# Every engine's list of steps in a cross-attention and FFN kernel of two layers written flat, in a new order

## The edit

Instructions, tiles and waits of each step stay the same. The loops are gone, and every engine's list is written out step by step in another order. In the head, the sync queue issues the load of the rows ahead of that of the output weights; ScalarE's queue issues the FFN weights directly behind the key and value weights and the rest of the turned rows two steps later; GpSimd clears the key tiles first and the value tiles later; VectorE takes the statistics first; the second query projection stands ahead of the keys of batch 1. From there on the steps of a batch no longer stand at fixed distances. Cut, with the indent taken off:

```diff
     load_ones()
-    load_wo()
     load_x()
     send_kf(1, 0, 2)
+    load_wo()
     send_k0(0, 0, 0, 4)
     send_k0(0, 2, 0, 4)
     send_k0(0, 1, 0, 4)
     send_shift(1)
+    send_shift(2)
     send_k0(1, 0, 0, 4)
+    send_shift(3)
     send_k0(1, 2, 0, 4)
-    send_shift(2)
     send_k0(1, 1, 0, 4)
-    send_shift(3)
+    send_shift(4)
     send_k1(0, 0)
+    send_shift(5)
     send_k1(0, 1)
-    send_shift(4)
-    load_ffn1()
-    send_shift(5)
     send_k1(0, 2)
+    send_k1(1, 0)
     send_shift(6)
-    send_k1(1, 0)
     send_k1(1, 1)
     send_shift(7)
+    load_ffn1()
...
-    zero_vx()
+    zero_kbd(0)
     center()
     rstd(0)
+    identities()
     rstd(1)
-    identities()
+    zero_vx()
     spread_kp(3)
-    zero_kbd(0)
     hi_q(1)
     split_q(1)
     zero_kbd(1)
...
-    for t in SECOND:
-        at(rstd1, t - 16, n=B)
-        at(hi_xn, t - 16, n=B)
-    for t in LAST:
-        at(rstd1, t - 16, n=B)
-        at(add_bias1, t - 17, n=B)
-        at(hi_xn, t - 16, n=B)
-        at(part_odd, t - 17, n=B)
+    add_bias1(1)
+    rstd1(1)
+    hi_xn(0)
+    hi_xn(1)
+    rstd1(2)
+    part_odd(0)
+    add_bias1(2)
+    rstd1(3)
+    hi_xn(2)
+    part_odd(1)
...
     load_wv()
+    load_ffn0()
     hi_kf(0, 0)
+    load_xt()
+    center_copy(0)
     hi_kf(0, 1)
-    load_ffn0()
     hi_kf(0, 2)
+    hi_kf(0, 3)
     spread_ka(1)
-    center_copy(0)
-    hi_kf(0, 3)
     hi_kf(1, 0)
     hi_kf(1, 1)
+    copy_qsa(0)
     hi_kf(1, 2)
-    copy_qsa(0)
     hi_kf(1, 3)
-    load_xt()
+    send_kf(1, 2, 4)
     hi_k(0, 0)
-    send_kf(1, 2, 4)
+    copy_qsa(1)
+    shift_first()
+    load_bias()
     copy_v(0)
-    load_bias()
-    copy_qsa(1)
+    exp(0, 0)
+    exp(0, 1)
     center_copy(1)
     scale_weights()
-    shift_first()
-    exp(0, 0)
+    exp(0, 2)
+    copy_v(1)
+    exp(0, 3)
...
-    for t in MAIN:
-        at(copy_ot, t + 3)
-        at(exp, t + 4, 1)
-        at(copy_hqt, t + 1, n=B)
-        at(copy_v, t + 4, n=B)
-        at(tanh, t + 2, n=B)
-        at(copy_up, t + 2, n=B)
-        at(exp, t + 4, 2)
-        at(exp, t + 4, 3)
-        at(copy_x1, t, n=B)
-        at(copy_ov, t + 4)
-        at(copy_qsa, t + 7)
-        at(send_odd, t - 9, n=B)
-        at(copy_xnt1, t - 10, n=B)
-        at(exp, t + 5, 0)
-        at(scale_h, t + 2, n=B)
-        at(copy_xqt, t + 3, n=B)
-    for t in SECOND:
-        at(copy_ot, t + 3)
-        at(exp, t + 4, 1)
-        at(exp, t + 4, 2)
-        at(exp, t + 4, 3)
-        at(copy_ov, t + 4)
-        at(send_odd, t - 9, n=B)
-        at(copy_xnt1, t - 10, n=B)
-        at(gelu, t - 12, n=B)
-    for t in LAST:
-        at(copy_xnt1, t - 10, n=B)
-        at(gelu, t - 12, n=B)
+    copy_ot(4)
+    exp(5, 1)
+    copy_hqt(2)
+    tanh(3)
+    copy_up(3)
+    exp(5, 2)
+    copy_v(5)
+    exp(5, 3)
...
+    stats(0)
+    scale_bq(0)
+    stats(1)
     lo_kf(0, 0)
     lo_kf(0, 1)
-    stats(0)
-    stats(1)
     lo_kf(0, 2)
-    scale_bq(0)
-    spread_kd(0)
     scale_q(0)
     lo_kf(0, 3)
     hi_qv(0)
+    spread_bv()
     split_qv(0)
+    scale_q(1)
+    spread_kd(0)
+    spread_kd(2)
     lo_kf(1, 0)
-    spread_kd(2)
     lo_kf(1, 1)
-    spread_bv()
     lo_kf(1, 2)
-    scale_q(1)
     lo_kf(1, 3)
     row_max(0, 0)
     row_max(0, 1)
     weight_means()
-    lo_k(0, 0)
     row_max(0, 2)
-    weight_scales()
     row_max(0, 3)
     stats(2)
+    stats(3)
+    lo_k(0, 0)
     row_max(1, 0)
     row_max(1, 1)
-    stats(3)
-    output_bias()
     scale_q(2)
...
-    for t in MAIN:
-        at(lo_k1, t - 3, n=2)
-        at(row_max, t + 1, 0)
-        at(x_max, t - 2, n=B)
-        at(h_max, t - 3, n=B)
-        at(x_step, t - 2, n=B)
-        at(h_step, t - 3, n=B)
-        at(scale_q, t + 3)
-        at(h_inverse, t - 3, n=B)
-        at(x_inverse, t - 2, n=B)
-        at(divide, t - 1)
-        at(row_max, t + 1, 1)
-        at(h_scale, t - 3, n=B)
-        at(row_max, t + 1, 2)
-        at(row_max, t + 1, 3)
-        at(residual, t - 1)
-        at(x_scales, t - 2, n=B)
-        at(stats_ffn, t - 1, n=B)
-        at(x_up, t - 2, n=B)
-        at(down_residual, t - 3, n=B)
-        at(gate_h, t - 2, n=B)
-        at(copy_shift, t + 1)
-        at(stats, t + 5)
-        at(norm_ffn, t - 1, n=B)
-    for t in SECOND:
-        at(row_max, t + 1, 0)
-        at(row_max, t + 1, 1)
-        at(scale_q, t + 3)
-        at(divide, t - 1)
-        at(outer_weights, t - 16, n=B)
-        at(row_max, t + 1, 2)
-        at(row_max, t + 1, 3)
-        at(lo_xn, t - 13, n=B)
-        at(inner_weights, t - 15, n=B)
-        at(residual, t - 1)
-        at(copy_shift, t + 1)
-        at(stats1, t - 11, n=B)
-        at(norm1, t - 12, n=B)
-    for t in LAST:
-        at(residual1, t - 18, n=B)
-        at(lo_xn, t - 13, n=B)
-        at(inner_weights, t - 15, n=B)
-        at(outer_weights, t - 16, n=B)
-        at(norm1, t - 12, n=B)
-        at(stats1, t - 11, n=B)
+    residual(2)
+    x_up(1)
+    stats_ffn(2)
+    h_scale(0)
+    gate_h(1)
+    norm_ffn(2)
+    copy_shift(4)
+    x_max(2)
+    down_residual(0)
+    x_step(2)
+    row_max(5, 0)
+    h_max(1)
+    x_scales(2)
+    lo_k1(1)
+    x_inverse(2)
+    x_up(2)
+    h_step(1)
+    row_max(5, 1)
+    scale_q(7)
...
+    divide(12)
+    norm1(1)
+    row_max(15, 2)
+    row_max(15, 3)
+    copy_shift(15)
+    residual(11)
+    stats1(2)
+    lo_xn(1)
+    stats1(3)
+    divide(13)
+    residual(12)
+    norm1(2)
+    inner_weights(0)
+    lo_xn(2)
+    divide(14)
+    norm1(3)
+    residual(13)
+    stats1(4)
+    stats1(5)
+    lo_xn(3)
+    divide(15)
+    norm1(4)
+    outer_weights(0)
+    inner_weights(1)
+    residual(14)
+    outer_weights(1)
+    norm1(5)
+    lo_xn(4)
+    residual(15)
+    stats1(6)
+    inner_weights(2)
+    residual1(0)
+    inner_weights(3)
...
     project_kf(0, 0)
+    center_q(0)
     project_kf(0, 1)
     project_kf(0, 2)
-    warm_up(1, 2)
-    center_q(0)
     project_kf(0, 3)
     project_q(0)
+    warm_up(1, 2)
+    project_q(1)
     project_kf(1, 0)
     project_kf(1, 1)
+    turn_qa(0)
     project_kf(1, 2)
-    turn_qa(0)
-    project_q(1)
     project_kf(1, 3)
     pass_a(0, 0)
     pass_a(0, 1)
     project_k(0, 0)
+    pass_a(0, 2)
+    pass_a(0, 3)
+    turn_qa(1)
     project_v(0)
-    turn_qa(1)
-    pass_a(0, 2)
-    center_q(1)
-    weight_sums()
-    pass_a(0, 3)
+    turn_m(0)
     project_q(2)
-    project_k(0, 1)
     pass_a(1, 0)
     pass_a(1, 1)
...
-    for t in MAIN:
-        at(project_o, t)
-        at(pass_b, t + 1, 2)
-        at(gate_up, t - 1, n=B)
-        at(down, t - 2, n=B)
-        at(turn_m, t + 2)
-        at(project_k1, t - 1, n=2)
-        at(values, t + 1, 0)
-        at(values, t + 1, 1)
-        at(pass_b, t + 1, 3)
-        at(pass_a, t + 3, 0)
-        at(turn_x1, t - 3, n=B)
-        at(pass_a, t + 3, 1)
-        at(values, t + 1, 2)
-        at(values, t + 1, 3)
-        at(project_q, t + 5)
-        at(turn_qa, t + 4)
-        at(turn_ov, t + 1)
-        at(pass_b, t + 2, 0)
-        at(pass_a, t + 3, 2)
-        at(pass_b, t + 2, 1)
-        at(turn_o, t + 1)
-        at(turn_xq, t, n=B)
-        at(project_v, t + 2, n=B)
-        at(pass_a, t + 3, 3)
-        at(turn_hq, t - 1, n=B)
-    for t in SECOND:
-        at(pass_b, t + 1, 2)
-        at(project_o, t)
-        at(pass_a, t + 3, 0)
-        at(turn_m, t + 2)
-        at(pass_b, t + 1, 3)
-        at(values, t + 1, 0)
-        at(values, t + 1, 1)
-        at(values, t + 1, 2)
-        at(values, t + 1, 3)
-        at(pass_a, t + 3, 1)
-        at(turn_qa, t + 4)
-        at(outer, t - 16, n=B)
-        at(turn_xn1, t - 13, n=B)
-        at(turn_ov, t + 1)
-        at(inner, t - 14, n=B)
-        at(pass_a, t + 3, 2)
-        at(pass_b, t + 2, 0)
-        at(pass_b, t + 2, 1)
-        at(pass_a, t + 3, 3)
-        at(turn_o, t + 1)
-        at(pair_weights, t - 13, n=B)
-    for t in LAST:
-        at(turn_xn1, t - 13, n=B)
-        at(outer, t - 16, n=B)
-        at(inner, t - 14, n=B)
-        at(pair_weights, t - 13, n=B)
+    project_o(1)
+    project_v(2)
+    turn_m(3)
+    gate_up(0)
+    project_k1(0)
+    pass_b(2, 2)
+    pass_b(2, 3)
+    pass_a(4, 0)
+    pass_a(4, 1)
+    turn_qa(5)
+    values(2, 0)
+    values(2, 1)
+    values(2, 2)
+    values(2, 3)
...
+    turn_xn1(0)
+    project_o(12)
+    pass_b(15, 0)
+    pass_b(15, 1)
+    pair_weights(0)
+    turn_ov(14)
+    turn_o(13)
+    pass_b(15, 2)
+    turn_xn1(1)
+    pass_b(15, 3)
+    project_o(13)
+    values(15, 0)
+    values(15, 1)
+    values(15, 2)
+    values(15, 3)
+    turn_xn1(2)
+    turn_o(14)
+    turn_ov(15)
+    inner(0)
+    pair_weights(1)
+    turn_o(15)
+    project_o(14)
+    turn_xn1(3)
+    inner(1)
+    project_o(15)
+    pair_weights(2)
+    outer(0)
+    pair_weights(3)
+    inner(2)
+    turn_xn1(4)
+    outer(1)
+    inner(3)
+    turn_xn1(5)
+    pair_weights(4)
+    outer(2)
+    inner(4)
+    pair_weights(5)
+    turn_xn1(6)
+    outer(3)
+    turn_xn1(7)
+    inner(5)
```

(409 more changed lines are left out.)

364 lines of the change are left out of this document (293 added, 71 removed).

## The program it belongs to

```python
def _layernorm(x, axis=-1, eps=1e-05):
    m = jnp.mean(x, axis=axis, keepdims=True)
    v = jnp.var(x, axis=axis, keepdims=True)
    return (x - m) / jnp.sqrt(v + eps)

# x: 8 x 128 x 128, ctx_1024: 8 x 120 x 128; 16 heads of 8, inner width 512
def _L0_xattn_ref(query, key, value, Wq, bq, Wk, bk, Wv, bv, Wo, bo):
    q = _split_heads(query @ Wq.T + bq)
    k = _split_heads(key @ Wk.T + bk)
    v = _split_heads(value @ Wv.T + bv)
    scores = jnp.einsum('bhqd,bhkd->bhqk', q, k) / np.sqrt(HEAD_DIM)
    scores = jnp.where(causal[None, None], NEG_INF, scores)
    attn = jax.nn.softmax(scores, axis=-1)
    out = jnp.einsum('bhqk,bhkd->bhqd', attn, v)
    out = out.transpose(0, 2, 1, 3).reshape(query.shape[0], q_len, EMBED_DIM)
    return out @ Wo.T + bo

def _L0_ffn_ref(x, w_gate, w_up, w_down):
    # _bitlinear: activations rounded to 8 bits per row, weights to -1, 0, 1
    gate = jax.nn.silu(_bitlinear(x, w_gate))
    up = _bitlinear(x, w_up)
    return _bitlinear(gate * up, w_down)

# _L1_xattn_ref: as _L0_xattn_ref, without the mask

def _L1_ffn_ref(x, W1, b1, W2, b2, scale):
    lt = jax.lax.dynamic_slice_in_dim(x, LORA_TOKEN_INDEX, LORA_DIM, axis=1)
    even = lt[:, ::2, :]
    odd = lt[:, 1::2, :]
    m1 = (even[:, :4, :, None] * odd[:, :4, None, :]).reshape(Bx, Hx, Dx)
    m2 = (even[:, 4:, :, None] * odd[:, 4:, None, :]).reshape(Bx, Dx, Hx)
    h = jnp.einsum('bsd,hd->bsh', x, W1) + scale * jnp.einsum('bsd,bhd->bsh', x, m1) + b1
    h = jax.nn.gelu(h, approximate=False)
    return jnp.einsum('bsh,oh->bso', h, W2) + scale * jnp.einsum('bsh,boh->bso', h, m2) + b2

x = x + _L0_xattn_ref(_layernorm(x), ctx_1024, ctx_1024, ...)
x = x + _L0_ffn_ref(_layernorm(x), ...)
x = x + _L1_xattn_ref(_layernorm(x), ctx_1024, ...)
x = x + _L1_ffn_ref(_layernorm(x), ...)
```

## Baseline

| | |
|---|---|
| time, median of 3 runs | 155.85 us (155.7 to 158.11) |
| the profiled execution | 156.1 us, span 154.3 us |
| PE busy | 135.4 us, 88% of the span |
| VectorE (DVE) busy | 131.7 us, 85% |
| ScalarE (ACT) busy | 102.8 us, 67% |
| GpSimd (POOL) busy | 74.7 us, 48% |
| mean granted TensorE clock | 0.978 of full speed |

### Profiler output for the unedited kernel

How to read it: one execution, slowest core, us unless ns; L and a number is a source line. 1 busy time by engine, 2 the same in 40 slices (tenths; PEclk the granted TensorE clock), 3 DMA queues, 4 the chain that set the end, 5 groups by cost and what they waited for, 6 DMA issues and landing times.

```text
span 154.3 us, 4572 instructions
## 1 busy us (share of the span) xinstructions
PE 135.4 (88%) x1419; PEld 93.4 (61%) x1427; DVE 131.7 (85%) x407; ACT 102.8 (67%) x233; POOL 74.7 (48%) x145
## 2 busy tenths in 40 slices
PE   6639599999999999999979696979999999799992
PEld 2325266666565656767756464656766665577982
DVE  6758979989999999999999999988899957699761
ACT  3424286645959597979788888877677773654650
POOL 8657514924655325654447345443152371777300
PEclk9965999999999999999999999999999999999999
DMA  5994331010000400000010000000000000000031
GB/s 156 233 222 153 102 105 36 20 32 20 11 21 16 138 2 13 8 13 20 11 30 11 20 17 20 15 16 1 1 5 4 6 4 10 5 4 5 9 101 35
DMA packets 7419, 6.37 MB, mean 41 GB/s; under 512 B 3876, under 2 KB 6500, under 8 KB 7396
## 3 DMA queue, kind: packets, MB, share of 16 engines
q1 hardware_dynamic: 6060, 3.96, 10.2%
q10 hardware_dynamic: 1336, 2.13, 4.5%
HBM read 4.01 MB, written 0.52 MB: 29 GB/s over the span
## 4 chain that ended last, share of the span: by engine, by line
PE 53%; DVE 17%; issue 13%; ACT 6%; DMA 6%; ACTq 2%; POOL 1%; SPq 1%; DVEq 0%; another core or an unknown queue 0%; POOLq 0%
PE psO L1499 7%; PE psB L1482 6%; DMA ki<-k_in 6%; PE psX L1588 5%; PE psA L1462 5%; DVE mxn L1031 5%; PE psB L1579 4%; PE psA L1460 4%; PE psB L1478 3%; PE psX L1384 2%; PE psK L1507 2%; PE psO L1355 2%; ACT th L754 2%; PE psX L1519 2%; PE psX L1513 2%
## 5 line engine op out<-in xcount | busy, mean ns | idle before, releaser
L1031 DVE TENSOR_REDUCE mxn<-psA 128x4 f16<-128x480 f32 x64 | 40.8, 653 | 1.9 <-PE psA L1462 0.9
L727 ACT ACTIVATE pt<-psB 120x512 f32<-120x512 f32 x64 | 37.1, 598 | 6.0 <-PE psB L1482 5.1
L1482 PEld LDWEIGHTS psB<-qs,kbd 100*120 100x120 f16 x256 | 22.6, 133 | 5.8 <-issue 0.8
L1482 PE MATMUL psB<-qs,kbd 100*120 100x128 f16 x256 | 24.7, 220 | 0.2
L1462 PE MATMUL psA<-kbd,qs 100*128 100x480 f16 x64 | 23.7, 375 | 1.3 <-DVE mxn L1031 0.6
L1499 PE MATMUL psO<-pt,vx 120*18 120x128 f32 x512 | 19.9, 276 | 0.0
L424 POOL TENSOR_TENSOR rs<-ve,mhalf 128x1 f32<-128x1 f32 x24 | 13.2, 553 | 5.5 <-DVE ve L937 5.4
L1499 PEld LDWEIGHTS psO<-pt,vx 120*18 120x18 f32 x512 | 11.0, 97 | 8.0 <-issue 3.3
L413 POOL CAST qx<-qf 128x256 f16<-128x256 f32 x15 | 5.9, 395 | 18.7 <-DVE qf L1022 18.7
L1478 PE MATMUL psB<-ci,ibf 120*120 120x512 bf16 x32 | 12.6, 394 | 0.2 <-ACT qs L708 0.2
L733 ACT COPY ov<-psO 128x256 f32<-128x256 f32 x16 | 6.0, 372 | 9.9 <-PE psO L1499 9.9
(11 more groups left out here) (158 smaller groups left out, 317.7 us busy)
## 6 DMA issues: line engine op xcount, KB each, us to landing
wf<-w_ffn ACTq DMA_DIRECT2D x1, 768.0 KB, 10.4
kbd<-kh SPq DMA_DIRECT2D x32, 15.0 KB
wf<-w_ffn SPq DMA_DIRECT2D x1, 512.0 KB, 3.8
ev<-xhl SPq DMA_DIRECT2D x32, 1.5 KB
out<-x SPq DMA_DIRECT2D x8, 64.0 KB, 1.6
ki<-k_in SPq DMA_DIRECT2D x1, 420.0 KB, 8.6
x<-x_in SPq DMA_DIRECT2D x1, 384.0 KB, 12.0
qi<-q_in ACTq DMA_DIRECT2D x1, 384.0 KB, 3.1
```

Of the source, the lines that this page charges most:

```text
L727: act.activation(pt[:, u % PR, :], psB[0:KK, u % 2, :], ACT.Exp).then_inc(s_exp, 1)
L1031: dve.tensor_reduce(mxn[:, j % 2, g:H:G], psA[:, u % 2, 0:PER * KK].rearrange("p (i k) -> p i k", i=PER), AX.X, ALU.max, negate=True).then ...
L1482: mm = pe.matmul(psB[0:KK, u % 2, i * 128:(i + 1) * 128], kbd[:, i, g, b, :], qs[0:KP, j % QS, g, :], start=ly == 1, stop=True, skip_group ...
```

## Measured

Faster: a run takes 4.9% less time than it did.

The kernel with the new lists takes 149.43 us (median of 4 runs, 147.55 to 149.84) against 155.96 us before, a ratio of 0.951 with a 95% interval of 0.943 to 0.960. All ratios here compare only the undisturbed executions of the two kernels, so they are not the quotient of the medians. The change makes the kernel faster by 6.5 us by the medians. The profiled execution took 149.08 us with a span of 147.2 us, 7.1 us less than the span before.

A forecast was written before the change was run, and what follows sets the result against it. VectorE was taken to bound the kernel up to about 96 us and TensorE behind that. Gains of 0.5 (middle), 1.5 (fill), 1.5 (FFN drain) and 0.5 us (end) sum to 4.0 off 155.85: 151.9 us, between 148.3 and 156.0.

The forecast's parts named there:

- Where the first FFN drains: From 96 to 108 us: row maxima and scores of layer 1 fill idle holes of TensorE and VectorE, 1.5 us.
- The last stretch: Last 11 us: TensorE idle 3.46 us, much of it the end of a chain of dependent steps; 0.5 us gained.
- The fill: Start of the kernel: second query, key spreads and key-tile clearing better placed around the wait for the contexts, 1.5 us.
- the middle: Full stretch where VectorE is busy 11.79 of 12 us: almost nothing to win, 0.5 us for all of it.
- the landing of the contexts: In the fill: the chain waits until 10.7 us for the contexts, and no order can bring these earlier.
- Issuing the FFN weights sooner: In the fill: these loads, on the other queue, share the same engines, already busy 0.85; no size of its own.
- The way to the slower side: Middle: an unready step ahead of row maxima in eight batches, 0.59 us each, costs 4.7 us, giving 159 us; slower had chance 0.12.

## Looking back

### Why the prediction was right, and which terms were off

The prediction put the kernel at 151.9 us, with 148.3 to 156.0 us as the range, and it took 149.43 us. The direction and the reason were right: the same work, with idle time taken out of the engine that bounds each stretch. The sum was 4.0 us, where the medians give 6.5 us and the traces 7.1 us. The terms below are judged on the traces, cut at the first row maximum of the third batch of layer 1's attention (91.4 us before, 89.3 us after) and at that of its last batch.

**Main cause of the gain.** Behind the first cut the old lists had TensorE and VectorE wait for each other, and the new ones let them run ready work there: from the cut to the end TensorE's idle time falls from 6.0 to 2.6 us and VectorE's from 11.2 to 7.5 us, and the trace gets 5.1 us shorter. It is the order there that does it. With the new order only up to the first cut the kernel gained 0.9%, with the new order up to the last batch as well 2.1% (151.71 us), with all of it 4.9%.

**Where the first FFN drains, the mechanism was right and the term too small.** The prediction counted 1.5 us for row maxima and scores of layer 1 that fill the holes. From the third to the last batch of layer 1's attention the trace is 3.9 us shorter (27.75 to 23.85 us). Only 2.0 of this are idle time of TensorE taken out (2.9 to 0.9 us). The other 1.8 us are less busy time, and part of it is borrowed: 38 matmuls more are left behind the last batch's first maximum, some 28 of them value products and some 8 of the closing steps of the attention (turning the sums and the quotient, output projection). With the new order in this stretch alone and the old one around it, the stretch took 24.1 us, the old tail then took 35.1 us in place of 32.9, and the kernel gained 0.8% only. The two stretches have to be judged together.

**The last stretch was mis-sized too.** The prediction gave it 0.5 us, since it looked at the last 11 us alone, where TensorE was idle 3.46 us, and took most of that for a chain that no order shortens; from 108 to 144 us it had no term at all. From the last batch's row maxima to the end the new kernel runs 314 matmuls in 31.7 us, where the old one ran 276 in 32.9 us: 1.2 us less with the borrowed work on top. With the old order put back from there on, and all else new, the time was 151.71 us, 2.3 us more, and the same 314 matmuls took 3.6 us more in the trace. TensorE then stood at two output projections and a turn (0.45, 0.87 and 0.22 us) with the last batch's scores behind them, and the last value products came 2.5 us later. These 3.6 us are what the old tail costs behind the new middle; against the old kernel as it was the tail gives 1.2 us.

**How much three steps can cost.** With two residuals of VectorE put ahead of a ready normalization, and one projection of TensorE moved, all else new, the kernel took 152.54 us, 3.1 us more: the residual waited 2.15 us for the projection, the normalization came at 124.62 us, not at 121.49 us, TensorE then stood still for 1.9 us and ran at half clock for a while. In the kernel before, no such residual waits; there the normalizations of the third and fourth batch wait 0.79 and 0.68 us for a turn that TensorE's list has behind value products, and the new list has the turn for the fourth ahead of them. That this is what the new tail wins by is a reading of the traces, and no run tests it.

**The fill and the middle: the sum fits by luck.** They were given 1.5 and 0.5 us. The trace is 2.0 us ahead at the first cut, and with only this part in the new order the kernel was faster by 0.9% (0.3 to 1.4%), 1.4 us. But the fill gave less than its term and the middle more. In the new kernel the first row maximum comes 0.8 us later than before; counted from the first key projection that needs the contexts it comes 3.4 to 4.0 us later in six traces with the new head and 4.0 us in three with the old, 0.6 us at most. From the fifth batch of layer 0 to the first cut, in the middle, the three traces with the old order take 48.4 to 48.8 us and the six with the new order 46.6 to 47.2 us, some 1.8 us in place of 0.5. The step that named the landing of the contexts as a fixed 10.7 us was wrong: that projection started between 9.85 and 12.09 us over the traces, early and late under either order of the loads. Issuing the FFN weights sooner did no harm, as forecast: with that load moved back, the ratio to the kernel before was 0.954 and 0.951 without.

**The way to the slower side**, steps that are not ready ahead of row maxima in each batch, did not come about in the middle. It is real, though: with the closing steps of five batches (turn, divide, projection, residual) put back behind each batch's values, the kernel took 174.55 us. TensorE waited 2.69 us for a bank at the first of them, and VectorE waited 12.7 us in all in front of divides and residuals that had row maxima behind them in its list.

The gains do not add. New order up to the first cut alone gave 0.9%, new order behind it alone 1.8%, both 4.9%. In the trace of the second, TensorE's clock fell to half behind a wait of 1.80 us at the seam, and the stretch from the third to the last batch took 25.5 us; with the same lists, the same wait and the full clock it took 24.1 us, against 23.85 in the new kernel. So 0.2 us are the seam's and 1.5 us the clock's in that trace. How often this happened in the other executions, and what else is in the missing 2.2%, is left open.

### What to carry to other kernels

When each engine runs a written list, look for steps that wait for another engine with ready work behind them in the same list, above all where one phase runs out and the next begins: the new order won 3.9 of 27.75 us there, and 1.8 of 48.4 us in the steady middle. Order what feeds the longest remaining chain first, leave closing steps for the holes of the next phase, and judge the two together, since either alone can give back what it wins. A kernel made of two orders has a seam of its own, so look in the trace of each kernel for the wait that an experiment seems to show, the one before the change included. Before moving a step, follow its PSUM bank through both lists; the closing steps of five batches put back at a bank that was not yet read, and ahead of row maxima, cost 25 us against the new kernel.

### What the hardware showed beyond this

Some VectorE steps of the fill took several times as long while GpSimd was at work. In the new kernel GpSimd's and VectorE's timelines read:

```profile
6.96 2.22 POOL L387 MEMSET vx<- 120x2304 f32 x1
...
9.28 1.03 POOL L477 TENSOR_TENSOR kbd<-kf,ci 100x480 f16<-100x480 f16 x1
```

```profile
8.16 1.31 DVE L1119 CAST qx<-qf 128x256 f16<-128x256 f32 x1
9.39 1.07 DVE L1131 COPY bvb<-ci 128x256 f32<-128x256 f32 x1
```

And before the change, GpSimd and then VectorE:

```profile
9.94 1.00 POOL L477 TENSOR_TENSOR kbd<-kf,ci 100x480 f16<-100x480 f16 x1 [1.90 <-DVE kf L968]
10.88 2.49 POOL L393 MEMSET kbd<- 96x2880 f32 x1
```

```profile
9.80 0.30 DVE L991 CAST qx<-qf 128x256 f16<-128x256 f32 x1
13.22 0.30 DVE L1003 COPY bvb<-ci 128x256 f32<-128x256 f32 x1
```

Before the change the cast started 0.14 us ahead of a GpSimd operation and took 0.30 us, and the copy started 0.15 us before the end of a memset and took 0.30 us too. Here the cast ends 0.29 us behind the end of the memset (9.18 us), and the copy 0.15 us behind that of the GpSimd operation (10.31 us). In turn the subtraction that follows the cast took 0.96 us before, under a GpSimd operation, and 0.28 us now. This agrees with the Trainium skill, SBUF — State Buffer, section "Who interferes with whom", by which copies and casts in a two-port mode and GpSimd take a shared pair of ports whole, and the other blocks.

TensorE's granted clock can fall behind idle gaps of under 2 us, and need not. With the old order up to the third batch of layer 1 and the new one behind it, the gap of 1.80 us from 96.3 us was followed by half clock (1.2 of 2.4 GHz) from about 100.5 to 103.5 us, and the mean of the window of 96 to 108 us was 0.86. With the three steps put back, the gap of 1.9 us was followed by half clock from about 127.5 to 130.5 us, and the window of 120 to 132 us has 0.86. But with the old order again behind the last batch, the lists are the same up to there and so is the gap of 1.80 us (from 93.8 us), and the clock stayed at 1.00: from the third to the last batch that trace takes 24.1 us and the first one 25.5 us. In the new kernel neither gap is there and the clock is 1.00 in both windows. The Trainium skill, TensorE: Matmul & The Clock Gate, section "What's actually happening", says that the throttled state is the default and that activity releases it. The traces agree in that both stretches at half clock came behind gaps, and the one without half clock shows that a gap of this size does not always bring it.
